# Attention summed before its projection, and gate rows read by DMA from single SBUF partitions

## The diff under test

Three things are changed together.

Attention: the products with the scores come first, on the normed input itself (`zv`, whose last column carries the weight of the position), in four wide products a batch; ScalarE copies the sums out of PSUM (`copy_sums`), and four narrow products with the attention weight matrix `att_w` follow (`weigh_sums`). Before, the input was projected first (65 columns a tile) and 16 narrow products followed.

Down bank: the input and the b2 rows, which two 512-column products put in (`begin_down`), now come in with two products of 256 columns, with `z2` kept beside the gates by GpSimd (`keep_z2`) so that both are turned together.

Gate rows: the copy in HBM is gone. Each of the sixteen DMAs of a batch reads one row of `gates_t`, which lies in one SBUF partition, 64 times.

The order of the work in each engine's stream is changed as well; those lines are left out here.

```diff
             def load_gates(b):
                 sp.wait_ge(gates_t_made, b + 1)
-                sp.dma_start(gate_rows[b], gates_t[b % 2][0:E, :]).then_inc(gate_rows_out, 16)
-                sp.wait_ge(gate_rows_out, 16 * (b + 1))
                 for pair in range(SPREAD if b == 0 else 0, PAIRS):
                     if b > 0:
                         sp.wait_ge(gated_made, (b - 1) * PAIRS + pair + 1)
                     for a in range(2):
-                        sp.dma_start(gate_bc[pair][a * H:(a + 1) * H, :], gate_rows[b, 2 * pair + a:2 * pair + a + 1, :].to_broadcast([H, SEQ])
-                                     ).then_inc(gate_in[pair], 16)
+                        row = gates_t[b % 2][2 * pair + a:2 * pair + a + 1, :].unsqueeze(1).to_broadcast([1, H, SEQ])
+                        sp.dma_start(gate_bc[pair][a * H:(a + 1) * H, :], row).then_inc(gate_in[pair], 16)
...
+            def keep_z2(b):
+                pool.wait_ge(z2_made, b + 1)
...
+                pool.tensor_copy(gates[:, :, H:2 * H], z2[b % 2][:, :, 0, :]).then_inc(z2_kept, 1)
...
+            def copy_sums(b):
+                act.wait_ge(sums_ps, b + 1)
+                act.activation(sums_t[:, :], bank_b[:, :], ACT.Copy).then_inc(sums_made, 1)
...
                 for q in range(TILES):
-                    last = nc.tensor.matmul(small_nh(b)[:, q, :], z[0:H, q * PARTS:(q + 1) * PARTS], wh, start=True, stop=True)
-                last.then_inc(h_ps, 1)
...
+                    last = nc.tensor.matmul(f2_cols(b)[:, q:q + 1], z[0:H, q * PARTS:(q + 1) * PARTS], wf[0:H, 1, 0:1], start=True, stop=True)
+                last.then_inc(f2_cols_ps, 1)
...
-                    for i in range(TILES):
-                        last = nc.tensor.matmul(att_ps[:, i, :], probs[:, j, i * PARTS:(i + 1) * PARTS], hv[b % 2][:, j, :],
-                                                start=(i == 0 and j == 0), stop=(i == TILES - 1 and j == TILES - 1),
-                                                skip_group_check=True)
...
+                    a = j % 2
+                    last = nc.tensor.matmul(bank_b[a * H:(a + 1) * H, :], zv[b % 2][:, j, :], probs[:, j, :], start=(j < 2), stop=(j >= 2))
+                last.then_inc(sums_ps, 1)
+
+            def weigh_sums(b):
+                pe.wait_ge(sums_made, b + 1)
+                for q in range(TILES):
+                    last = nc.tensor.matmul(att_ps[:, q, :], sums_t[:, q * PARTS:(q + 1) * PARTS], att_w[:, :], start=True, stop=True)
+                last.then_inc(att_done, 1)
...
-            def begin_down(b):
-                if b > 0:
-                    pe.wait_ge(moe_made, b)
-                nc.tensor.matmul(down_bank[0:H, :], unfold[:, :], z2_t[b % 2][0:H, :], start=True, stop=False)
-                nc.tensor.matmul(down_bank[H:2 * H, :], b2_rows[H:2 * H, :], gates_t[b % 2][H:2 * H, :], start=True, stop=False)
+            def add_first_rows(b):
+                for a in range(2):
+                    now = slice(a * SEQ // 2, (a + 1) * SEQ // 2)
+                    nc.tensor.matmul(down_bank[a * H:(a + 1) * H, now], first_w, gates_t[b % 2][:, now], start=False, stop=False)
...
-                nc.vector.tensor_tensor(hv[n][:, :, 0:H], small_nh(b)[:, :, 0:H], hv[n][:, :, H:NH].to_broadcast([PARTS, TILES, H]),
-                                        ALU.mult).then_inc(hv_made, 1)
+                nc.vector.tensor_tensor(zv[n][:, :, 0:ONE], z1[n][:, :, 0, 0:ONE], zv[n][:, :, ONE:H].to_broadcast([PARTS, TILES, ONE]),
+                                        ALU.mult).then_inc(zv_made, 1)
```

More of the change, by code:

```diff
@@ L16, in tower @@
     TILES = SEQ // PARTS
-    E = gate_att.shape[1] - H
+    E = gate_first.shape[1]
     F = ffn_cols.shape[0]
@@ L26, in tower @@
     NH = H + 1
+    QUARTER = PARTS // 4
     ONE = H - 1
@@ L89, in tower @@
         exp_r = sb("exp_r", [PARTS, TILES])
-        hv = [sb(f"hv{n}", [PARTS, TILES, H + 1]) for n in range(2)]
+        zv = [sb(f"zv{n}", [PARTS, TILES, H]) for n in range(2)]
+        sums_t = sb("sums_t", [PARTS, SEQ])
         probs = sb("probs", [PARTS, TILES, SEQ])
@@ L163, in gates_loaded @@
             return b + (1 if pair >= SPREAD else 0)
-        ids_in, rows_in, edge_in, conv_in, turned_in, gate_wh_in, bc_in, w1_in, last_in, ffn_in = [
-            sem(n) for n in ("ids_in", "rows_in", "edge_in", "conv_in", "turned_in", "gate_wh_in", "bc_in", "w1_in",
+        ids_in, rows_in, edge_in, conv_in, turned_in, gate_w_in, bc_in, w1_in, last_in, ffn_in = [
+            sem(n) for n in ("ids_in", "rows_in", "edge_in", "conv_in", "turned_in", "gate_w_in", "bc_in", "w1_in",
                              "last_in", "ffn_in")]
@@ L182, in tower @@
         centred_made = [sem(f"centred_made{n}") for n in range(3)]
-        z1_made, z1_t_ps, z1_t_made, f2_ps, f1_ps, h_ps = [
-            sem(n) for n in ("z1_made", "z1_t_ps", "z1_t_made", "f2_ps", "f1_ps", "h_ps")]
+        z1_made, z1_t_ps, z1_t_made, f2_ps, f1_ps, f2_cols_ps = [
+            sem(n) for n in ("z1_made", "z1_t_ps", "z1_t_made", "f2_ps", "f1_ps", "f2_cols_ps")]
         f2_read, s_min_made, s_max_made, f2_diff_made, exp_a_made, exp_b_made, exp_r_made, exp_v_made = [
@@ L187, in tower @@
                              "exp_r_made", "exp_v_made")]
-        probs_made, hv_made, att_done, att_made, att_neg_made, att_exp_made, h1_made, h1_beta_made = [
-            sem(n) for n in ("probs_made", "hv_made", "att_done", "att_made", "att_neg_made", "att_exp_made", "h1_made",
+        probs_made, zv_made, sums_ps, sums_made, att_done, att_made, att_neg_made, att_exp_made, h1_made, h1_beta_made = [
+            sem(n) for n in ("probs_made", "zv_made", "sums_ps", "sums_made", "att_done", "att_made", "att_neg_made", "att_exp_made", "h1_made",
                              "h1_beta_made")]
@@ L271, in inverse_deviation @@
                 pool.tensor_tensor(t["rstd"][:, :], t["var"][:, :], minus_half[:, :], ALU.pow).then_inc(rstd_made[n], 1)
+            def keep_z2(b):
+                pool.wait_ge(z2_made, b + 1)
+                if b == 0:
+                    pool.wait_ge(z2_ones, 2)
+                    pool.wait_ge(gates_zero, 1)
+                else:
+                    pool.wait_ge(gates_t_ps, b)
+                pool.tensor_copy(gates[:, :, H:2 * H], z2[b % 2][:, :, 0, :]).then_inc(z2_kept, 1)
             def add_beta(b):
@@ L314, in _ @@
             gather(1, 2)
+            gather(1, 3)
             gather(2, 0)
-            gather(1, 3)
             gather(2, 1)
+            gather(2, 2)
             gather(2, 3)
-            gather(3, 1)
             pool.wait_ge(const_made, 3)
             inverse_deviation(0, 0)
-            gather(2, 2)
             gather(3, 0)
+            gather(3, 1)
             gather(3, 2)
             gather(3, 3)
+            inverse_deviation(0, 1)
             pool.wait_ge(bc_in, 16)
             add_beta(0)
+            inverse_deviation(1, 0)
+            inverse_deviation(0, 2)
             rotate_gate()
-            inverse_deviation(1, 0)
-            inverse_deviation(0, 1)
-            inverse_deviation(0, 2)
+            keep_z2(0)
             inverse_deviation(1, 1)
             add_beta(1)
+            keep_z2(1)
             inverse_deviation(0, 3)
             inverse_deviation(1, 2)
+            keep_z2(2)
             add_beta(2)
             inverse_deviation(1, 3)
-            add_beta(3)
+            keep_z2(3)
             inverse_deviation(2, 0)
+            inverse_deviation(2, 1)
             write_y(0)
-            inverse_deviation(2, 1)
+            inverse_deviation(2, 2)
             write_y(1)
-            inverse_deviation(2, 2)
             write_y(2)
             inverse_deviation(2, 3)
+            add_beta(3)
         @block.scalar
@@ L431, in _ @@
             copy_last_rows(1)
+            copy_score_weights()
             copy_windows(2, 0)
-            copy_score_weights()
             copy_z1(0)
+            copy_last_rows(2)
+            copy_windows(2, 2)
             exps(0)
+            copy_windows(2, 3)
             copy_convolution(1)
-            copy_windows(2, 2)
-            copy_last_rows(2)
-            copy_windows(2, 3)
             save_h0(1)
             copy_windows(3, 0)
+            copy_sums(0)
             exp_negative_part(0)
-            copy_convolution(2)
             copy_windows(3, 2)
             copy_windows(3, 3)
+            copy_last_rows(3)
+            copy_z1(1)
+            copy_convolution(2)
             save_h0(2)
-            copy_last_rows(3)
+            exps(1)
             copy_z2(0)
-            copy_z1(1)
             exp_gap(0)
+            copy_sums(1)
             copy_convolution(3)
@@ L453, in _ @@
             copy_gates(0)
-            exps(1)
+            exp_negative_part(1)
             hide(0, 0)
-            exp_negative_part(1)
+            copy_z1(2)
+            copy_z2(1)
             hide(0, 1)
             hide(0, 2)
-            copy_z1(2)
+            exp_gap(1)
             hide(0, 3)
```

(249 more changed lines are left out.)

105 lines of the change are left out of this document (46 added, 59 removed).

## The program it belongs to

```python
out = einsum('btkh,ohk->bto', emb[idx], W) + b                 # 9 taps around each token id
# attention, on layernorm(h)
h = inp @ W;  f1 = h @ a1;  f2 = h @ a2
e = leaky_relu(f1[:, :, None] + f2[:, None, :], 0.01)
h_prime = softmax(e) @ h;  return elu(h_prime)
# experts, on layernorm(h): top 2 of 16, weights by softmax
h = relu(einsum('bsh,ehf->bsef', x, w1) + b1)
expert_out = einsum('bsef,efh->bseh', h, w2) + b2
y = x + sum(topk_w * selected expert_out);  return layernorm(y) * gamma + beta
```

## The kernel as it stood

| | before |
|---|---|
| time, median of 2 runs (lowest to highest) | 158.91 us (158.44 to 159.37) |
| the profiled execution: time / span of its trace | 158.73 us / 156.9 us |
| TensorE products, busy (share of the span) | 134.3 us (86%) |
| VectorE / ScalarE / GpSimd, busy | 101.8 / 62.0 / 41.7 us |
| mean granted TensorE clock | 0.971 of full speed |
| moved by DMA | 15.58 MB, mean 99 GB/s |

### Its profile

How to read it: one execution, slowest core, us unless ns; L and a number is a source line. 1 busy time by engine, 2 the same in 40 slices (tenths; PEclk the granted TensorE clock), 3 DMA queues, 4 the chain that set the end, 5 groups by cost and what they waited for, 6 DMA issues and landing times.

```text
span 156.9 us, 2446 instructions
## 1 busy us (share of the span) xinstructions
PE 134.3 (86%) x795; PEld 76.2 (49%) x795; DVE 101.8 (65%) x378; ACT 62.0 (40%) x132; POOL 41.7 (27%) x53
## 2 busy tenths in 40 slices
PE   0998894799999999999979699999899898899720
PEld 0985562588767562473912366572345222322320
DVE  3987566647989889969654978957967114620342
ACT  2114353043533226656326065442762625651500
POOL 4877785001620002220000400001930700000370
PEclk9999999699999999999999999999999999999975
DMA  4577847950000156000046600026620046600011
GB/s 104 119 221 219 233 146 198 312 215 4 0 0 0 58 170 183 5 2 0 13 138 206 191 0 0 8 59 200 205 78 0 8 130 206 215 22 0 0 59 46
DMA packets 7904, 15.58 MB, mean 99 GB/s; under 512 B 1732, under 2 KB 2500, under 8 KB 7876
## 3 DMA queue, kind: packets, MB, share of 16 engines
q1 hardware_dynamic: 6416, 10.51, 21.5%
q0 software_dynamic: 1280, 4.72, 10.4%
q10 hardware_dynamic: 196, 0.21, 0.5%
HBM read 14.77 MB, written 0.66 MB: 98 GB/s over the span
## 4 chain that ended last, share of the span: by engine, by line
PE 43%; DMA 18%; issue 17%; POOL 12%; DVE 5%; ACT 2%; SPq 1%; DVEq 0%; POOLq 0%
PE bank L638 10%; PE bank L650 8%; DMA win<-gate_rows 8%; POOL win L264 8%; PE bank L567 5%; DMA win<-in_emb,window_at 5%; PE bank L600 5%; DMA gate_rows<-gates_t 3%; POOL ln_rstd L271 3%; PE bank L549 2%; PE bank L643 2%; DVE gated L1019 2%; PE bank L616 2%; DMA out<-y_out 1%; PE bank L657 1%
## 5 line engine op out<-in xcount | busy, mean ns | idle before, releaser
L416 ACT ACTIVATE hidden<-bank 128x512 f32<-128x512 f32 x64 | 34.3, 600 | 33.8 <-PE bank L638 29.1
L638 PE MATMUL bank<-gated,w_sb 64*128 64x512 f32 x128 | 34.8, 626 | 3.8 <-DVE gated L1019 2.7
L271 POOL TENSOR_TENSOR ln_rstd<-ln_var,minus_half 128x4 f32<-128x4 f32 x12 | 13.5, 1123 | 90.9 <-DVE ln_var L918 90.9
L1019 DVE TENSOR_TENSOR gated<-win,z_t 128x512 f32<-128x512 f32 x30 | 20.5, 700 | 15.0 <-DMA win<-gate_rows 14.9
L650 PE MATMUL bank<-hidden,ffn_raw 128*64 128x512 f32 x128 | 29.7, 600 | 0.0
L638 PEld LDWEIGHTS bank<-gated,w_sb 64*128 64x128 f32 x128 | 11.8, 185 | 17.8 <-DVE gated L1019 10.5
L264 POOL DMA_INDIRECT win<-in_emb,window_at x16 | 16.8, 1051 | 5.7 <-issue 4.5
L650 PEld LDWEIGHTS bank<-hidden,ffn_raw 128*64 128x64 f32 x128 | 8.3, 136 | 19.0 <-issue 13.0
L600 PEld LDWEIGHTS bank<-hv,probs 128*128 128x128 f32 x128 | 14.6, 192 | 1.4 <-issue 1.4
L600 PE MATMUL bank<-hv,probs 128*128 128x65 f32 x128 | 15.0, 275 | 0.2
L549 PE MATMUL bank<-ident,win 128*128 128x128 f32 x64 | 10.4, 289 | 4.7 <-DMA win<-in_emb,window_at 4.6
(11 more groups left out here) (121 smaller groups left out, 176.6 us busy)
## 6 DMA issues: line engine op xcount, KB each, us to landing
win<-gate_rows SPq DMA_DIRECT2D x60, 128.0 KB, 3.0
ffn_raw<-in_ffn_cols SPq DMA_DIRECT2D x1, 544.0 KB, 10.9
last_sb<-in_last_rows SPq DMA_DIRECT2D x2, 260.0 KB, 6.7
w_sb<-in_w SPq DMA_DIRECT2D x1, 512.0 KB, 9.9
out<-y_out SPq DMA_DIRECT2D x4, 128.0 KB, 2.0
win<-in_emb,window_at POOLq DMA_INDIRECT x16, 4.0
turned_raw<-in_turned_small ACTq DMA_DIRECT2D x1, 176.5 KB, 3.5
conv_w<-in_conv_chunks SPq DMA_DIRECT2D x1, 160.0 KB, 2.8
```

What stands on the lines that cost most here:

```text
L271: pool.tensor_tensor(t["rstd"][:, :], t["var"][:, :], minus_half[:, :], ALU.pow).then_inc(rstd_made[n], 1)
L416: act.activation(hidden[:, 2 * (n % HIDDEN_PAIRS) + a, :], up_banks[2 * (n % 2) + a][:, :], ACT.Relu).then_inc(hidden_made, 1)
L638: nc.tensor.matmul(up_banks[2 * (n % 2) + a][:, :], w1_sb[half, pair, :], gated[half, pair, :], start=True, stop=True).then_inc(up_ps, 1)
L1019: nc.vector.tensor_tensor(gated[:, pair, :], gate_rows_now, z2_t[b % 2][:, :], ALU.mult).then_inc(gated_made, 1)
```

## On the chip

| | before | after |
|---|---|---|
| time, median of 2 runs each | 158.91 us | 321.22 us (320.92 to 321.51) |
| ratio to before, 95% interval | | 2.02 (2.008 to 2.034) |
| the profiled execution: time / span | 158.73 / 156.9 us | 321.51 / 319.6 us |
| TensorE products, busy (share of the span) | 134.3 us (86%) | 175.0 us (55%) |
| VectorE waited for gate rows | 14.9 us | 187.5 us |

The kernel takes twice as long. The DMA view of the changed kernel, to be laid beside the earlier trace rows: 40 slices of 8 us each, then a queue (packets, MB, share of 16 engines) and the gate rows' issues (KB each, median us to landing).

The account below looks back on a forecast made before the run. The repeated gate reads were taken to bound the kernel: about 51 us before them, 60 reads in 294 us, about 14 us behind, making 359 us of span and 360 us of time; range 220 to 430.

Parts of the forecast that it names:

- That the read would decide, and not TensorE: Gate rows: reading one SBUF partition 64 times per DMA sets the time, TensorE's gains vanish in the waiting; slower 0.75.
- The price of one read: Each 128 KB gate DMA: one partition feeds only one engine's worth, 27 GB/s, so 4.9 us; near bound 0.6 us.
- The estimate of 4.75 us a read: Gate reads at 27.6 GB/s, since partitions 0 to 3 share a port: 4.75 us each, kernel about 350 us.
- The length of the line: The 60 gate reads go one behind another and take 294 us, from about 51 us on.
- What lies before and behind the line: Around the gate reads: about 51 us before; behind, one pair's products and 11.5 us from the last fold, about 14 us.
- The gain of the rest: Attention, down bank opening and projection spare TensorE 6 to 7 us; with 0.6 us reads and some hop gone, 150 us.
- the hop: Gate rows' way through HBM before the broadcasts: 1.55 us on the chain near the end, removed by the change.

## Review

### Why the prediction was right, and 39 us too long

The main cause: each gate DMA reads one SBUF partition 64 times, and all reads that leave by one group of partitions (four neighbours, and the four that lie 32 further on) share about 27 GB/s, although all 16 DMA engines ask. The 60 reads took 250.7 us in one line, and the kernel went from 158.9 to 321.2 us. With the gate rows sent through HBM again and all else as changed it took 147.0 us; with each DMA reading 64 partitions once in place of one 64 times, also 147.0 us. With every second read moved 16 partitions on, so that two groups were read in turn, it took 218.3 us; moved 32 on, 319.7 us.

Point by point:

- That the read would decide, and not TensorE: right. VectorE waited 187.5 us for gate rows (14.9 us before), and TensorE's share of the span fell from 86% to 55%.
- The price of one read. It had been set at 4.9 us, on the ground that one partition feeds only one DMA engine's worth, with 27 GB/s as the pace of a busy engine in one slice of the trace before. With all reads confined to four neighbouring partitions a read took 4.88 us. The number was right, but what it stood for was not one engine: all 16 were busy, and what gave 27 GB/s was the way out of SBUF. That the two numbers met was in part luck. The slice, 215 GB/s at "five tenths", lies before the first gate row, among the loads of the inputs, and its share was 0.55; the slice in which the kernel before moved gate rows at that rate was busier (the two slices, from the trace before: us, busy us of PE, PEld, DVE, ACT and POOL with their instructions, granted clock, DMA share, GB/s):

```profile
31.40:35.30 3.90, 3.90 (x34) 3.28 (x30) 1.76 (x2) 1.82 (x4) 0.00 (x0) 0.95 0.55 216
133.40:137.30 3.90, 3.34 (x16) 1.17 (x16) 2.48 (x4) 2.52 (x5) 0.00 (x0) 1.00 0.63 215
```

  The second slice gives 215/(16 x 0.63) = 21 GB/s an engine, 6.1 us a read, and with the same sum a kernel of about 435 us, outside the range of 220 to 430. The estimate of 4.75 us a read from the Trainium skill (SBUF — State Buffer, section Door 1: The DMA port swizzle) named the way out of SBUF as the limit, a port that partitions 0 to 3 share, and the 4.81 us from one issue to the next in the backlog are near it.
- The length of the line, 60 x 4.9 = 294 us: this step failed. It took every read as behind the one before. In the changed kernel the rows lie in partitions 0 to 15, and where the queue goes on from one group of four partitions to the next, reads of both overlap: the average was 4.18 us, the line 250.7 us, and the rate swung between 27 and 40 GB/s. With all reads held to one group the rate stayed near 27 GB/s, the line was 292.6 us and the kernel took 364.2 us, close to the 360 us that had been forecast for a line without overlap.
- What lies before and behind the line: forecast 51 and 14 us, measured 51.8 and 17.1 us. The 14 us had been one pair's products and 11.5 us from the last fold to the end. The end took only 7.9 us, but ahead of the fold stood the down products of four pairs, and the clock had fallen to its lower level in the waits: 0.50 as the last pair's four `up` records ran, 2.08 us in place of 1.13 us, and 0.54 in most of the down products. Their 16 records (start us, us, what), in the changed kernel and in the one with the gate rows sent through HBM:

```profile
305.46 5.43 PE L675 MATMUL bank<-hidden,ffn_raw 128*64 128x512 f32 x16
```

```profile
132.45 3.65 PE L680 MATMUL bank<-hidden,ffn_raw 128*64 128x512 f32 x16
```

- The gain of the rest, put at 6 to 7 us of TensorE and some of the hop, 150 us in all. With the gate rows sent through HBM again the kernel took 147.0 us, so the sum came out near, but not by these terms. TensorE's busy time fell by 5.2 us (134.3 to 129.1), and only 3.3 us of that is on the products that were changed: attention 15.0 to 9.1 + 4.4 = 13.5 us (about 3.2 us had been forecast), the opening of the down bank 4.3 to 2.7 us, the projection 4.0 to 3.8 us. Another 1.4 us is on the products of the convolution, which were not changed; in that stretch, the first 52 us, the granted clock was 0.97 before and 1.00 with the gate rows through HBM. The attention products before:

```profile
L600 PE MATMUL bank<-hv,probs 128*128 128x65 f32 x128 | 15.0, 275 | 0.2
```

  The rest, about 7 us of the 12.5 us by which the span shrank (156.9 to 144.4), is idle time of TensorE that went. That a better order of the streams brought it is not shown, and the spans of the kernel before themselves lay between 153.2 and 163.3 us in seven executions. And the hop gave nothing: without it and without the slow read, with 64 partitions read once each, the kernel took 147.0 us, as with it.

What stays open: whether the order of the streams brought the idle time down, and which of its moves; none was run by itself. The kernels with reads from 64 partitions, 16 or 32 further on, and from four partitions ran once each. The direct read in the kernel before the change, without the rest, wasn't tried.

### What to carry to other kernels

Ask of every DMA not only how many bytes it moves and over how many engines, but from how many places in SBUF they come: 128 KB from 64 partitions could be issued every 0.6 us and landed in 2.3 us, 128 KB from one partition came every 4.8 us where the queue was full, and landed in 15.2 us. Here a row that must be repeated over many partitions was better taken from HBM (147.0 us against 321.2 us). Where it has to come from SBUF, reading in turn from partitions 16 apart, and not 32, lets successive DMAs go by different ways; that still took 218.3 us. And before a hop is cut, see whether it ends last: here the kernel with it and the one without took the same 147.0 us.

### What the runs showed of the hardware

- Reads of partitions of one group of four, or of p and p+32, shared 27 GB/s; reads of p and p+16 ran side by side at 52 GB/s, from one queue and in its order.
- Two DMAs of one queue overlapped where their sources lay in different groups: with a new group after every four reads a read took 4.18 us on average, with a single group 4.88 us.
- DMA engines that wait for a source count as busy: 0.86 of their time at 37 GB/s. The share alone doesn't tell a fast transfer from a starved one. In the stretch from 98 to 108 us of the changed kernel (us, busy us of each engine and their instructions, granted clock, DMA share, GB/s)

```profile
98.00:108.00 10.00, 4.47 (x10) 1.31 (x12) 3.69 (x16) 1.15 (x3) 1.17 (x1) 0.50 0.86 37
```

  one sees the other price of the waits too: TensorE had stood idle for 5.3 and 3.6 us before its products with w1, and the granted clock was 0.50, the 1.2 GHz level.
- Narrowing a product from 65 columns to 1 saved little: 265 ns a record before, 236 ns in the kernel with the gate rows sent through HBM, so 4.0 us over the kernel became 3.8 us. The line of the kernel before:

```profile
L592 PE MATMUL bank<-gate_wh,z_t 64*128 64x65 f32 x32 | 4.0, 265 | 0.0
```
